# Attention and experts on one core: the product of e with the combined weight as three fp32r products

### Which function is being tuned?

```python
hc = layernorm(x)                                   # x: 32 x 112 x 256
Sim = (hc @ w1)[:, :, None] + (ctx @ w2)[:, None, :] \
      + einsum('bid,bjd->bij', hc * w3, ctx) + b    # ctx: 32 x 375 x 256
A = softmax(Sim, axis=2)
hq_hat = einsum('bij,bjd->bid', A, ctx)
hc_bar = einsum('bi,bid->bd', softmax(max(Sim, axis=2), axis=1), hc)[:, None, :]
feats = concatenate([hc, hq_hat, hc * hq_hat, hc * hc_bar], axis=-1)
x = x + tanh(g_xattn) * (feats @ W_qv + b_qv)       # W_qv: 1024 x 256
# then a layer norm, a gate that keeps the two best of 8 experts,
# all 8 products h @ We[e] (256 x 256), weighted and added to x
```

### What does the change do?

The float32 product of eT with wp becomes three fp32r products for each half k of the contraction, as those of hq and f are. For each batch ScalarE copies eT and wp, rounded, into eT_hi and wp_hi, and GpSimd subtracts to form eT_lo and wp_lo, ahead of its hT_lo. Waits that held eT and wp until TensorE had read them now hold them until the low halves are formed.

```diff
--- before.py
+++ after.py
@@ -153,6 +153,10 @@
         f_hi = sb("f_hi", [P, KD, L], F32R)
         f_lo = sb("f_lo", [P, KD, L], F32R)
         wp = sb("wp", [P, KD, D])
+        wp_hi = sb("wp_hi", [P, KD, D], F32R)
+        wp_lo = sb("wp_lo", [P, KD, D], F32R)
+        eT_hi = sb("eT_hi", [P, KD, L], F32R)
+        eT_lo = sb("eT_lo", [P, KD, L], F32R)
         x2 = [sb(f"x2_{p}", [L, D]) for p in range(XR)]
         xt = [sb(f"xt{p}", [P, D]) for p in range(TR)]
         stats2 = sb("stats2", [P, 6])
@@ -242,6 +246,10 @@
         s_f_hi = sem("s_f_hi")
         s_f_lo = sem("s_f_lo")
         s_wp = sem("s_wp")
+        s_wp_hi = sem("s_wp_hi")
+        s_wp_lo = sem("s_wp_lo")
+        s_eT_hi = sem("s_eT_hi")
+        s_eT_lo = sem("s_eT_lo")
         s_qv = sem("s_qv")
         s_x2 = sem("s_x2")
         s_stats2 = sem("s_stats2")
@@ -427,10 +435,13 @@
                     for k in range(KD):
                         split_product(bank_q[0:L, 0:D], (f_hi[:, k, :], f_lo[:, k, :]),
                                       (wqv_hi[:, KD + k, :], wqv_lo[:, KD + k, :]), False, False)
-                    pe.wait_ge(s_eT, b + 1)
-                    pe.wait_ge(s_wp, b + 1)
-                    for k in range(KD):
-                        mm = pe.matmul(bank_q[0:L, 0:D], eT[b % 3][:, k, :], wp[:, k, :], start=False, stop=k == KD - 1)
+                    pe.wait_ge(s_eT_hi, b + 1)
+                    pe.wait_ge(s_eT_lo, b + 1)
+                    pe.wait_ge(s_wp_hi, b + 1)
+                    pe.wait_ge(s_wp_lo, b + 1)
+                    for k in range(KD):
+                        mm = split_product(bank_q[0:L, 0:D], (eT_hi[:, k, :], eT_lo[:, k, :]),
+                                           (wp_hi[:, k, :], wp_lo[:, k, :]), False, k == KD - 1)
                     mm.then_inc(s_qv, 1)
                 if t >= 0:
                     pe.wait_ge(s_h, t + 1)
@@ -531,7 +542,7 @@
                     act.wait_ge(s_eT_tr, b + 1)
                     wait(act, s_f, b - 2)
                     wait(act, s_hc_sum, b - 2)
-                    wait(act, s_qv, b - 2)
+                    wait(act, s_eT_lo, b - 2)
                     act.copy(eT[b % 3][:, :, :], bank_er[:, 0:KD * L].rearrange("q (k l) -> q k l", k=KD)).then_inc(s_eT, 1)
                     if b == 0:
                         act.wait_ge(s_cols, 16)
@@ -546,6 +557,7 @@
                     act.wait_ge(s_av, b + 1)
                     wait(act, s_qv, b)
                     act.copy(hq_hi[:, :, :], bank_h[:, 0:KD * L].rearrange("q (k l) -> q k l", k=KD)).then_inc(s_hq_hi, 1)
+                    act.copy(eT_hi[:, :, :], eT[b % 3][:, :, :]).then_inc(s_eT_hi, 1)
                 if s == 0:
                     act.wait_ge(s_rinv, s + 1)
                     wait(act, s_aT_tr, s)
@@ -557,6 +569,8 @@
                     act.wait_ge(s_f, s)
                     wait(act, s_qv, s - 1)
                     act.copy(f_hi[:, :, :], f[:, :, :]).then_inc(s_f_hi, 1)
+                    act.wait_ge(s_wp, s)
+                    act.copy(wp_hi[:, :, :], wp[:, :, :]).then_inc(s_wp_hi, 1)
                 slot(s, 2)
                 if has(s + 2):
                     b = s + 2
@@ -657,7 +671,7 @@
                 dve.wait_ge(s_hc, b + 1)
                 if b == 0:
                     dve.wait_ge(s_wqv, 16)
-                wait(dve, s_qv, b)
+                wait(dve, s_wp_lo, b)
                 for k in range(KD):
                     ins = dve.scalar_tensor_tensor(out=wp[:, k, :], in0=wqv[:, 3 * KD + k, :], scalar=hc[:, b, k:k + 1],
                                                    in1=wqv[:, k, :], op0=ALU.mult, op1=ALU.add)
@@ -811,8 +825,12 @@
                     low(wqv_lo[:, :, :], wqv[:, KD:3 * KD, :], wqv_hi[:, :, :], s_wqv_split)
                 slot(s, 1)
                 if has(s - 1):
+                    pool.wait_ge(s_eT_hi, s)
+                    low(eT_lo[:, :, :], eT[(s - 1) % 3][:, :, :], eT_hi[:, :, :], s_eT_lo)
                     pool.wait_ge(s_f_hi, s)
                     low(f_lo[:, :, :], f[:, :, :], f_hi[:, :, :], s_f_lo)
+                    pool.wait_ge(s_wp_hi, s)
+                    low(wp_lo[:, :, :], wp[:, :, :], wp_hi[:, :, :], s_wp_lo)
                 if t >= 0:
                     pool.wait_ge(s_hT_hi, t + 1)
                     low(hT_lo[t % HR][:, :, :], hT[t % 2][:, :, :], hT_hi[t % HR][:, :, :], s_hT_lo)
```

### Where does the old version spend its time?

One profiled execution on the slowest core, in us unless ns is written; L12 is line 12 of the kernel. 1 busy time (PEld: TensorE's weight loads), 2 busy tenths in 40 slices (PEclk: granted clock), 3 DMA queues, 4 the chain that ended last, 5 costly groups with the idle time before them and its releaser, 6 DMA issues.

```text
span 383.4 us, 7460 instructions
## 1 busy us (share of the span) xinstructions
PE 364.8 (95%) x2086; PEld 305.7 (80%) x2086; DVE 298.7 (78%) x1088; ACT 213.8 (56%) x598; POOL 226.5 (59%) x284
## 2 busy tenths in 40 slices
PE   6698499999999999999999999999999999999996
PEld 5477378888888888888888888888888888888884
DVE  1568799899776898887786877986776898776676
ACT  3667366466555655665466656655656566534340
POOL 1265454855665557747655656929646677556684
PEclk9989699999999999999999999999999999999999
DMA  7866433333423324333323332332423332200000
GB/s 180 254 205 175 146 106 105 117 99 91 139 79 107 109 83 131 99 123 108 105 80 96 102 118 89 111 119 65 131 77 115 88 96 71 64 26 27 26 28 27
DMA packets 29016, 39.48 MB, mean 103 GB/s; under 512 B 2832, under 2 KB 24848, under 8 KB 28976
## 3 DMA queue, kind: packets, MB, share of 16 engines
q1 hardware_dynamic: 28688, 38.74, 34.0%
q10 hardware_dynamic: 288, 0.28, 0.3%
HBM read 31.67 MB, written 3.67 MB: 92 GB/s over the span
## 4 chain that ended last, share of the span: by engine, by line
PE 84%; DVE 7%; DMA 4%; issue 2%; POOL 1%; ACT 1%; SPq 0%; DVEq 0%; ACTq 0%; POOLq 0%
PE bank_m L357 39%; PE bank_h L462 10%; PE bank_q L357 10%; PE bank_s L397 9%; PE bank_q L433 6%; PE bank_t L470 3%; DMA x_in<-in_x 2%; PE bank_t L406 2%; PE bank_t L440 2%; PE bank_er L449 1%; DMA xt<-x 1%; DVE xt L591 1%; DVE hc_junk L713 1%; PE bank_er L411 1%; DVE wp L662 1%
## 5 line engine op out<-in xcount | busy, mean ns | idle before, releaser
L489 ACT ACTIVATE o_act<-bank_m,w 128x256 f32<-128x256 f32 x162 | 67.9, 470 | 58.3 <-PE bank_m L357 58.0
L357 PE MATMUL bank_m<-wexp_hi,hT_hi 128*128 128x512 f32 x224 | 91.3, 408 | 0.0
L357 PE MATMUL bank_m<-wexp_lo,hT_hi 128*128 128x512 f32 x224 | 88.5, 395 | 0.0
L357 PE MATMUL bank_m<-wexp_hi,hT_lo 128*128 128x512 f32 x224 | 88.5, 395 | 0.0
L770 POOL TENSOR_TENSOR f_lo<-f,f_hi 128x224 fp32r<-128x224 f32 x32 | 21.6, 674 | 56.5 <-ACT f_hi L559 56.4
L462 PE MATMUL bank_h<-aT,c_in 125*128 125x112 f32 x384 | 50.6, 284 | 0.0
L357 PEld LDWEIGHTS bank_m<-wexp_lo,hT_hi 128*128 128x128 f32 x224 | 42.1, 188 | 10.2
L397 PE MATMUL bank_s<-cT,qT 128*112 128x375 f32 x128 | 47.4, 494 | 1.2 <-ACT qT L540 1.2
L357 PEld LDWEIGHTS bank_m<-wexp_hi,hT_hi 128*128 128x128 f32 x224 | 42.2, 188 | 7.5
L357 PEld LDWEIGHTS bank_m<-wexp_hi,hT_lo 128*128 128x128 f32 x224 | 42.3, 189 | 7.3
L462 PEld LDWEIGHTS bank_h<-aT,c_in 125*128 125x128 f32 x384 | 47.9, 201 | 0.0
(11 more groups left out here) (94 smaller groups left out, 840.2 us busy)
## 6 DMA issues: line engine op xcount, KB each, us to landing
cT<-in_ctx_t SPq DMA_DIRECT2D x32, 375.0 KB, 4.4
c_in<-in_ctx SPq DMA_DIRECT2D x32, 375.0 KB
x_in<-in_x SPq DMA_DIRECT2D x32, 112.0 KB, 2.3
out_x<-xt SPq DMA_DIRECT2D x28, 128.0 KB, 3.2
wexp<-in_We SPq DMA_DIRECT2D x8, 256.0 KB, 4.4
wqv<-in_W_qv SPq DMA_DIRECT2D x1, 1024.0 KB, 12.4
xt<-x SPq DMA_DIRECT2D x8, 112.0 KB, 2.2
xt<-x SPq DMA_DIRECT2D x8, 96.0 KB, 2.1
```

The costliest lines, as they stand in the source:

```text
L357: mm = pe.matmul(dst, lhs[a], rhs[b], start=first and n == 0, stop=last and n == 2)
L489: ins = act.activation(o_act[t % 2][:, 2 * (u - 1) + j, :], bank_m[n % 3][:, j * D:(j + 1) * D], ACT.Copy, scale=w8[:, t, 2 * u + j:2 * u ...
```

### What were the times without the change?

| | |
|---|---|
| time, median of 3 runs | 384.94 us (384.01 to 384.95) |
| profiled execution | 385.18 us, span 383.4 us |
| TensorE matmul (PE) | 364.8 us busy, 95% of the span, 2086 instructions |
| TensorE weight load (PEld) | 305.7 us, 80% |
| VectorE (DVE) | 298.7 us, 78% |
| ScalarE (ACT) | 213.8 us, 56% |
| GpSimd (POOL) | 226.5 us, 59% |
| chain that ended last | PE 84% of the span, DVE 7%, DMA 4% |

### Faster or slower?

New time over old: 1.069, so slower.

The changed kernel took 411.82 us (median of 4 runs, 407.53 to 412.23) against 384.48 us of the kernel before: 1.069 times as long, 95% interval 1.065 to 1.073. It is 27.3 us slower, where 3.4 us less had been forecast.

The account below looks back on a forecast made before the run. TensorE, busy for 95% of the span, was taken to bound the kernel. Its saving of 5.1 us, less 1 to 2 us for late rstd and the start, left a gain of 3 to 4 us: 381.5 us, range 378.5 to 388.

Parts of the forecast that it names:

- The saving on TensorE: e's product on TensorE: 0.70 us as six fp32r products against 0.86 in float32, 0.16 saved per batch, 5.1 over 32.
- What it adds lies on engines with room: Added work fits beside TensorE: GpSimd 67 us more, to about 294; ScalarE some 38 more, to 252; eT_lo within GpSimd's wait.
- The place ahead of rstd: wp_lo before rstd on GpSimd moves rstd by 1.4 to 2 us; steps with rstd already late lose about 1 us.
- 1 to 2 us: Allowance for added latency from late rstd and for the start, taken off the 5.1 us saved.
- The strongest way to the other side: GpSimd's 67 us make rstd late in most tiles or slow VectorE: 13 us lost, near 392 us; slower overall given 0.22.
- ScalarE's part: Copies on ScalarE for each batch: 0.38 us for eT_hi, an estimated 0.8 for wp_hi, some 38 us in all.

### Why was the prediction wrong?

The main cause is the time that the two low halves take on GpSimd, 2.1 us for each batch. Two subtractions of their sizes that nobody reads, put into the kernel before, cost 21.2 us by themselves (405.0 against 383.7 us). The changed kernel with three of GpSimd's sums left out, 63.6 us of its time against the 68.6 us of the low halves, came back from 411.8 to 384.5 us. That the changed kernel is slower than the one with unread subtractions, although its product saves time, comes mostly of the start (at the scores of batch 8 it was 5.6 us behind the kernel before, the other 2.3) and of one step in which TensorE's clock fell.

**The saving on TensorE was right.** 0.16 us for each batch had been read from the chain, 0.86 us for the float32 product against 0.70 us. Without the low halves' subtractions the kernel gained 0.17 us with each batch from batch 8 on. The sum of 5.1 us was too large, since TensorE does not lead alone in the first eight batches: 381.5 us were measured, 2.2 below the kernel before.

**"What it adds lies on engines with room" is the step that failed.** GpSimd was busy for 59% of the span and idle for 157 us, and 67 us were put into that idle time. Those 67 us were met, in part because two errors cancelled: eT_lo took 0.85 us in place of 0.67, wp_lo 1.29 in place of 1.43. But GpSimd, VectorE and ScalarE work in a round: rstd on GpSimd, h and then wp and f on VectorE, f_hi on ScalarE, f_lo, the other low halves and the sums on GpSimd, and the next rstd. Much of GpSimd's idle time is its wait for VectorE and ScalarE in that round (48.7 us for the variances of the first layer norm even in the changed kernel), so it is not free to be filled. In the changed kernel one round, from rstd to rstd, took 12.2 us without TensorE, where TensorE in the kernel before went from the one tile's h to the next one's in 10.4 us; rstd had no lead left by which to hide the difference, and TensorE stood for 1.4 us. So work on GpSimd lengthens the step in many places, although GpSimd is only 72% busy in the end. The same unread work put into GpSimd's idle places cost as much, 404.5 us.

**The place ahead of rstd was rightly seen as a danger, and wrongly taken for the whole of it.** The prediction let wp_lo move rstd by 1.4 to 2 us, and gave "1 to 2 us" for late rstds and the start. The start alone came to 5.6 us, up to the scores of batch 8, and TensorE waited for h 14 times, 15.6 us in all. For six of these tiles rstd had started 3.8 to 4.7 us ahead of TensorE's transposition in the kernel before; in the changed kernel it came 2.1 to 3.6 us later against TensorE (its waits counted in), so more than that move was lost there. But with the low halves behind rstd the kernel took 415.0 us: TensorE then waited 21.2 us for wp_lo, and 0.4 for h.

**The strongest way to the other side was named, and sized at under half:** rstd late in most of the 28 tiles or VectorE slowed, for 13 us, to end near 392 us. Both came. VectorE waited for rstd 18 times, and, with the same instructions, was busy for 323.3 us in place of 298.7. Memsets on GpSimd, which leave wp at its 555 ns, cost as much as subtractions, 404.0 us, so added reads that collide with wp are not needed for the loss. ScalarE's part was oversized and did not matter: its busy time rose by 20.0 us in place of 38, and with its copies in place and the low halves not formed the kernel took the 381.5 us.

**One term was missing: TensorE's clock.** A late h can cost more than the wait. In the changed kernel's stretches (us, busy times and numbers of instructions of PE, PEld, DVE, ACT and POOL, then the granted clock, the DMA share and GB/s):

```profile
280.00:285.00 5.00, 5.00 (x28) 3.97 (x27) 3.90 (x17) 3.50 (x10) 4.92 (x6) 1.00 0.31 106
285.00:290.00 5.00, 1.85 (x14) 1.63 (x13) 1.39 (x8) 0.59 (x2) 4.00 (x6) 0.82 0.18 38
290.00:295.00 5.00, 5.00 (x23) 4.71 (x22) 3.03 (x14) 2.56 (x9) 3.22 (x3) 0.50 0.43 124
295.00:300.00 5.00, 5.00 (x15) 3.62 (x14) 1.76 (x6) 2.23 (x6) 2.36 (x3) 0.65 0.16 66
```

and the timeline there:

```profile
287.92 0.54 POOL L841 TENSOR_TENSOR rstd<-veps,neghalf 128x1 f32<-128x1 f32 x1
...
288.50 0.80 DVE L713 TENSOR_SCALAR h<-xt,mv,rstd 128x256 f32<-128x256 f32 x1 [4.46 <-POOL rstd L841]
...
289.36 0.69 PE L451 MATMUL bank_t<-ident,h 128*128 128x128 f32 x2 [3.15 <-DVE h L713]
```

TensorE stood for 3.15 us, and then its granted clock was 0.50, the level of 1.2 GHz, while it worked on without a gap. The kernel fell 7.4 us behind in this one step. Such a wait need not lower the clock: with the unread subtractions in the kernel before, TensorE stood for 3.07 us in the same step, its granted clock was 1.00 in the 5 us behind, and the step cost 3.2 us; with memsets it stood for 3.02 us there, and the clock fell to 0.50 again. One execution of the changed kernel with a mean granted clock of 0.983 took 407.5 us, three at 0.958 to 0.967 took 411.8 to 412.2; by these, an estimate, the clock is some 4 of the 27.3 us.

What stays open: which part of the loss is the bare length of GpSimd's work, and which part VectorE operations that are held up while GpSimd runs. Neither was tried without the other. Nor does any run show why the changed kernel loses 3.3 us more than the one with unread subtractions by batch 8.

### What carries over to other kernels?

An engine's idle share is no measure of its room. Ask what it idles for: where the waits run from engine to engine and back to it within one step, work put there lengthens the step once the round takes as long as the engine that leads, even where each single result had a lead, and moving it within the round only changes which result comes late. To price it before a change is built, put unread work of the same size at the same place and look at the time; and count a step's gain only from where its engine leads.

### What did the runs show of the hardware?

A tiny VectorE operation can last until GpSimd's current one ends. From the changed kernel's timeline, first VectorE, then GpSimd:

```profile
195.40 1.05 DVE L732 TENSOR_SCALAR hc<-hc_sum,batt_rinv 128x2 f32<-128x2 f32 x1
```

```profile
195.06 1.36 POOL L793 TENSOR_TENSOR o_pair<-o_act 128x512 f32<-128x512 f32 x1 [1.67 <-ACT o_act L500]
```

hc writes two columns and takes 0.23 us in 17 of the 32 batches; here it ended at 196.45 us, as the sum on GpSimd ended at 196.42. A memset does the same. From the kernel before with memsets added, first VectorE, then GpSimd:

```profile
206.04 1.28 DVE L625 CAST top_idxf<-top_idx 128x4 f32<-128x4 uint32 x1
```

```profile
206.03 1.27 POOL L821 MEMSET junk_w<- 128x1400 f32 x1
```

Eight of the 16 top_idxf copies there lasted 1.27 to 1.29 us, each beside a memset that had begun up to 0.02 us earlier; the other eight took 0.15 to 0.17 us. GpSimd's operations vary as well, though no run shows by what: eT_lo took 854 ns in the mean, from 657 to 1929, and f_lo of the same size 705.

The Trainium skill, page "SBUF — State Buffer", section "Who interferes with whom", says that VectorE and GpSimd share a pair of ports to the memory, which is locked for one of them at a time; that a VectorE instruction with two inputs there collides with GpSimd instructions that read it, and not with those that only write. The traces agree: wp, with two such inputs, took 555 ns before, 584 with the unread subtractions, 634 with them at the idle places, and 555 with memsets. What they add is that freeing wp of this collision did not bring the time back.
